# A graph network's edge sweeps: transpose, product and picks moved to other places in a chunk's order

**Profiler page.** One profiled execution on the slowest core, in us unless ns is written; L12 is line 12 of the kernel. 1 busy time (PEld: TensorE's weight loads), 2 busy tenths in 40 slices (PEclk: granted clock), 3 DMA queues, 4 the chain that ended last, 5 costly groups with the idle time before them and its releaser, 6 DMA issues.

```text
span 11535.2 us, 169234 instructions
## 1 busy us (share of the span) xinstructions
PE 9721.3 (84%) x49910; PEld 8201.2 (71%) x49910; DVE 6803.4 (59%) x9993; ACT 7027.0 (61%) x7283; POOL 8151.3 (71%) x8404
## 2 busy tenths in 40 slices
PE   4888888888188888888866888888887699999994
PEld 3777777777067777777755777777775588888884
DVE  5666666666166666666655666666665344444442
ACT  2666666666056666666634666666664577777772
POOL 6777777777657777777765777777776677777776
PEclk8999999999599999999988999999998899999997
DMA  3333333333133333333323333333332122222221
GB/s 97 104 98 104 100 102 104 98 104 98 25 105 105 98 103 98 104 102 99 104 66 91 105 99 103 104 98 104 98 104 78 40 59 53 59 59 54 57 59 25
DMA packets 430013, 1000.58 MB, mean 87 GB/s; under 512 B 168672, under 2 KB 268225, under 8 KB 397976
## 3 DMA queue, kind: packets, MB, share of 16 engines
q0 software_dynamic: 268800, 464.14, 17.8%
q1 hardware_dynamic: 161176, 536.02, 13.3%
HBM read 869.94 MB, written 129.62 MB: 87 GB/s over the span
## 4 chain that ended last, share of the span: by engine, by line
issue 37%; PE 27%; POOL 18%; ACT 12%; ACTq 2%; DMA 1%; DVE 1%; POOLq 0%; DVEq 0%; SPq 0%
PE pY L681 19%; POOL gathered L515 18%; ACT hot_key L567 6%; PE pY L702 5%; PE pY L683 2%; ACT apart L562 2%; ACT flags L775 2%; ACT not_near L578 1%; ACTq L209 1%; ACT pe_attr L766 1%; ACT xeT L753 1%; ACTq L211 1%; PE pY L432 1%; ACT pT L768 1%; DMA edge_w<-in_edge_w 0%
## 5 line engine op out<-in xcount | busy, mean ns | idle before, releaser
L681 PE MATMUL pY<-part,hot_key 128*128 128x400 f32 x40672 | 8579.9, 363 | 157.7 <-ACT not_near L578 92.9
L681 PEld LDWEIGHTS pY<-part,hot_key 128*128 128x128 f32 x40672 | 7399.7, 189 | 285.1 <-issue 97.3
L515 POOL DMA_INDIRECT gathered<-conv_table,idx x5952 | 5820.3, 978 | 2463.4 <-issue 1827.9
L814 DVE TENSOR_REDUCE xe<-pY 128x16 f32<-128x400 f32 x5084 | 2884.5, 569 | 3212.0 <-PE pY L683 3207.3
L562 ACT ACTIVATE apart<-key_pair,zone_lane 128x1408 f16<-128x1408 f16 x1984 | 2798.2, 1457 | 428.5 <-PE pY L683 195.8
L567 ACT ACTIVATE hot_key<-apart 128x1408 fp32r<-128x1408 f16 x1984 | 2610.3, 1363 | 0.0
L515 POOL DMA_INDIRECT gathered<-max_table,idx x1860 | 1760.3, 946 | 611.0 <-issue 566.8
L683 PE MATMUL pY<-near_mask,not_near 128*128 128x400 bf16 x5084 | 1744.6, 343 | 0.0
L895 DVE TENSOR_REDUCE msg<-gathered 128x256 f32<-128x2304 f32 x744 | 1561.8, 2099 | 13.0
L753 ACT COPY xeT<-pT 80x128 f32<-80x128 f32 x744 | 193.0, 259 | 1964.4 <-PE pT L692 1964.4
L702 PE MATMUL pY<-edge_w,xeT 80*128 80x432 f32 (+1 forms) x2976 | 1060.7, 478 | 322.0 <-ACT xeT L753 322.0
(11 more groups left out here) (125 smaller groups left out, 1551.4 us busy)
## 6 DMA issues: line engine op xcount, KB each, us to landing
key_pair<-key_rows SPq DMA_DIRECT2D x248, 1408.0 KB, 6.7
scanned<-run_pair SPq DMA_DIRECT2D x248, 416.0 KB
gathered<-conv_table,idx POOLq DMA_INDIRECT x5952
attr_pair<-in_attr SPq DMA_DIRECT2D x186, 208.0 KB, 2.5
gathered<-max_table,idx POOLq DMA_INDIRECT x1860, 2.3
conv_table<-gathered SPq DMA_DIRECT2D x24, 504.0 KB, 3.3
conv_table<-rows SPq DMA_DIRECT2D x18, 504.0 KB, 3.4
gathered<-scanned,idx POOLq DMA_INDIRECT x392, 2.3
```

Of the source, the lines that this page charges most:

```text
L515: e.indirect_dma_start(out=G[s][:, t, 0:width], out_offset=None, in_=table[:, :], in_offset=bass.IndirectOffsetOnAxis(ap=idx[s][:, t:t + 1 ...
L681: e.matmul(pG[bank], hot_key[s][:, z, at:at + P], part[:, z * NEAR:(z + 1) * NEAR, :], start=(z == 0 and k == 0), stop=False)
L814: e.tensor_reduce(xe[s][:, j * D:(j + 1) * D], pG[j % BANKS].rearrange("p (r d) -> p d r", d=D), AX.X, ALU.max).then_inc(s_pick.sem, 1)
```

**Old kernel.**

| | us |
|---|---|
| median of 3 runs | 11537.06 (11536.31 to 11539.17) |
| the profiled execution's own time | 11536.99 |
| its span in the profile | 11535.2 |
| TensorE busy | 9721.3 (84%) |
| GpSimd busy | 8151.3 (71%) |
| ScalarE busy | 7027.0 (61%) |
| VectorE busy | 6803.4 (59%) |

**Reference program.**

```python
def _nnconv(x, src, dst, edge_attr, ew, eb, rw, rb):
    W = (edge_attr @ ew + eb).reshape(edge_attr.shape[0], x.shape[1], rw.shape[1])
    xj = x[src]
    msg = jnp.einsum('ei,eio->eo', xj, W)
    agg = jax.ops.segment_sum(msg, dst, num_segments=x.shape[0])
    return agg + x @ rw + rb
...
for i in range(N_LAYERS - 1):                       # N_LAYERS = 3
    h = _nnconv(h, src, dst, edge_attr, edge_w[i], edge_b[i], root_w[i], root_b[i])
    h = _batchnorm(h, bn_gamma[i], bn_beta[i])
    h = jax.nn.relu(h)
h = _nnconv(h, src, dst, edge_attr, edge_w[-1], edge_b[-1], root_w[-1], root_b[-1])
...
msg = inputs[src] * timestamp                       # second network
h = jax.ops.segment_max(msg, dst, num_segments=inputs.shape[0])
```

**Patch.** TensorE's transpose of a chunk's first lot comes one tile later, with its product, and the second product comes behind all four head tiles of the next chunk. ScalarE copies the first transpose ahead of the factors and flags, and the second one between the first two hot maps and the others. VectorE picks the next chunk's tiles 2 and 3 inside its next body, around the reduction of the gathered rows, not at the end of the body before.

```diff
             def pe_body(e, c1, c2):
-                for j in range(HEAD, HEAD + 3):
+                for j in range(HEAD, HEAD + 4):
                     pe_step(e, c1, j)
                 pe_turn(e, c1, 0)
-                pe_step(e, c1, HEAD + 3)
+                pe_step(e, c1, HEAD + 4)
                 pe_product(e, c1, 0)
-                for j in range(HEAD + 4, tp):
+                for j in range(HEAD + 5, tp):
                     pe_step(e, c1, j)
                 if c2 is not None:
                     pe_hots(e, c2)
@@
                 pe_turn(e, c1, 1)
                 if c2 is not None:
-                    pe_step(e, c2, 2)
+                    for j in range(2, HEAD):
+                        pe_step(e, c2, j)
                 pe_product(e, c1, 1)
-                if c2 is not None:
-                    pe_step(e, c2, 3)
@@
             def act_body(e, c, c1, c3):
+                act_turn(e, c1, 0)
                 act_factors(e, c1)
                 act_flags(e, c1)
-                act_turn(e, c1, 0)
                 if c is not None:
                     act_store(e, c)
+                if c3 is not None:
+
+                    gate(e, "act", s_gath, number(c1) * tp + (tp + b_gath))
+                    hots_begin(e, keyed, *c3, b_abs)
                 act_turn(e, c1, 1)
                 if c3 is not None:
-
-                    gate(e, "act", s_gath, number(c1) * tp + (tp + b_gath))
-                    hots_begin(e, keyed, *c3, b_abs)
                     hots_end(e, *c3, b_abs)
@@ body, max sweep
                     m_g = mark(tt(e, rows_of(0, tg), g[:, 0:tg, 0:D], by[:, 0:tg, :], ALU.mult))
+                    next_picks(2)
                     need(m_g)
                     pool_columns_read()
-                    next_picks(4)
+                    next_picks(3, 4)
@@ body, convolution
                     m_g = mark(tt(e, g4[:, 0:tg, :, 0:EF], g4[:, 0:tg, :, 0:EF],
                                   factors.unsqueeze(2).to_broadcast([P, tg, D, EF]), ALU.mult))
+                    next_picks(2)
                     need(m_g)
                     m_tg = total(0, tg)
+                    next_picks(3)
                     need(m_tg)
                     pool_columns_read()
                     next_picks(4)
@@ end of body
                 next_picks(*range(9, tp))
-                head_picks(0, 1, 2, 3)
+                head_picks(0, 1)
@@ vec, ahead of the loop
-                for j in range(HEAD):
+                for j in range(2):
                     pick(e, (0, 1), j)
```

More of the change, by code:

```diff
@@ L785, in act_body @@
             def act_body(e, c, c1, c3):
+                act_turn(e, c1, 0)
                 act_factors(e, c1)
                 act_flags(e, c1)
-                act_turn(e, c1, 0)
                 if c is not None:
                     act_store(e, c)
-                act_turn(e, c1, 1)
                 if c3 is not None:
@@ L795, in act_body @@
                     hots_begin(e, keyed, *c3, b_abs)
+                act_turn(e, c1, 1)
+                if c3 is not None:
                     hots_end(e, *c3, b_abs)
```

**Estimate beforehand.** In the convolutions GpSimd's gathers were to bind at 20.56 us a chunk once TensorE's two waits went: 1.29 us less in 372 chunks, 480 us, with nothing from the max sweep, giving 11060 us, range 10920 to 11220.

**Effect.** The edit saved 4.5% of the run time.

The changed kernel takes 11019.49 us (11017.71 to 11022.28, 8 runs) beside 11538.16 us (11536.31 to 11542.1, 8 runs) before: a ratio of 0.955, 95% interval 0.954 to 0.9561, 519 us less.

A forecast was written before the change was run, and what follows sets the result against it.

The forecast's parts named there:

- TensorE stood nearest to the limit: Convolution sweeps: TensorE is the nearest limit, stopping 1.37 us at the first transpose and 0.87 us at the product; both waits go.
- other picks: VectorE's picks in the new order, at old durations, come 3 us or more before the tiles that reuse their banks.
- GpSimd binds next: Convolutions after the change: GpSimd's 16 gathers a chunk take 20.56 us, more than TensorE's 19.6 us, so they set the pace.
- its floor: GpSimd's time per convolution chunk: 16 gathers at 978 ns and 0.307 us of issue each, 20.56 us.
- The convolutions' gain: Chunks go from 21.85 to 20.56 us, 1.29 us less in each of 372 chunks, 480 us.
- the max sweep gains nothing: Max sweep: 15 gathers at 946 ns and 0.305 us are 18.8 us, its chunk is 18.82 us; no gain.
- TensorE has 19.6 us of work in a chunk: Convolution chunk of 21.85 us without the waits of 1.37 and 0.87 us leaves TensorE 19.6 us of work.
- ScalarE's second copy just fits behind two hot maps: Second copy stands behind two maps and their ends, 5.5 us, with 6.8 us available before the product.

**Why the prediction was right.**

The kernel was predicted at 11060 us (10920 to 11220) and took 11019.49 us.

The main cause: before, a convolution's chunk took 21.86 us, the time once round a ring of TensorE and ScalarE; the new orders bring this ring below the time of GpSimd's gathers, which then set the pace, at 20.35 us a chunk. The ring is a chunk's first product, four tiles and its second transpose on TensorE, then on ScalarE, in the order of its program, the copy of that transpose, the hot maps, the factors and flags and the next chunk's first copy, for which that chunk's first product waits. The chain of waits of the kernel before, once round (start, us, what):

```profile
2008.58 1.47 PE pY L702 x4
...
2016.64 0.12 PE pT L692
...
2018.82 0.14 ACT apart L562
...
2030.21 0.17 ACT xeT L753
...
2030.49 1.47 PE pY L702 x4
```

That GpSimd is the limit after the change is shown from two sides. TensorE's new order alone, with the other engines' orders as they were, brought 11529 to 11090 us, and GpSimd then had 65% of the chain of waits. And with one gather of sixteen left out of each convolution chunk, the changed kernel fell from 11019 to 10565 us, 1.22 us a chunk.

That the ring was the limit before is read from the chain; no run took away one of its waits alone. An estimate from the rows fits it: TensorE's new order leaves three tiles of 1.65 us between the product and the second transpose where there were four, 21.86 - 1.65 = 20.2 us, and with that order alone two such transposes came 20.22 us apart (2000.88 to 2021.10), less than the 20.7 us of GpSimd's chunk there.

Point by point:

- That TensorE stood nearest to the limit, and lost 1.37 us a chunk at the first transpose for VectorE's fifth pick (the last of the five reductions that take the tiles' values out of PSUM) and 0.87 us at the product for ScalarE's copy, was half right. Both waits went, and the transpose and the product now follow at once; For other picks, which the prediction had 3 us ahead of the tiles that need them, TensorE now waits some 0.8 us a chunk: VectorE comes late, as it waits 3.79 us for the gathers. But the two waits were not what the chunk paid for. VectorE has no piece in the round above, so the wait for the pick lay beside the chain. And with TensorE's new order alone the product still waited for the copy, 0.75 us in most chunks, and yet 439 us came.
- That GpSimd binds next was right, but its floor, 16 gathers of 978 ns and 0.307 us of issue each, was mis-sized in two ways that partly cancel. The prediction took the mean gather of before as fixed, and it left out the 0.30 us of issue (idle time with no releaser) at each chunk's first gather, which the trace of before counts as wait for VectorE's index. With it the floor would have been 20.56 + 0.30 = 20.86 us. In the changed kernel a gather takes 948 ns, which gives back 16 x 0.03 = 0.48 us a chunk; measured, a chunk takes 20.35 us. The convolutions' gain, predicted as 480 us, was 564 us.
- That the max sweep gains nothing missed a loss: it grew by 50 us, 2326.2 to 2376.0. The shorter gathers of the convolutions and the longer ones here are one mechanism, which stood in no term of the prediction. A gather that starts while VectorE's scan runs (the running sum or maximum over the chunk's messages, one a chunk) takes longer by what is left of the scan, less some 0.18 us. In the convolutions the change moved the scan off such a start, and in the max sweep onto one. Putting the max sweep's picks back gave 10950 us, and its mean gather went from 973 to 945 ns. With the picks put back in every sweep, the convolutions' gathers were busy 137 us more than that, and the kernel took 11086.6 us, 136.6 us more than 10950. So the moved picks were worth having for the place that they give the scan, not for TensorE's fifth pick. The convolutions gained 84 us more than predicted and the max sweep lost 50; that these nearly cancel is luck.
- That TensorE has 19.6 us of work in a chunk was too high: 19.1 us where it set the pace, with 15 gathers. The prediction took off only the idle time that the rows print. From the start of the tile's last matmul to the start of the product is 0.18 us when nothing waits, and was 2008.58 - 2007.37 = 1.21 us before: 1.03 us lost, not 0.87. For the transpose it was 2005.72 - 2004.01 = 1.71 us, 1.53 us lost, not 1.37. The printed idle begins only at the modelled end of a matmul that would have overlapped the next one. The size did no harm here, since GpSimd's 20.35 us came first.
- That ScalarE's second copy just fits behind two hot maps was right, and of no weight: with ScalarE's order put back the kernel took 11017 us, the same. The product then waited 0.94 us, inside the 1.2 us that TensorE has to spare. TensorE's order is not needed either where the other two are new: with it put back, 11034 us. So more than one of the orders lets GpSimd's gathers set the pace or comes near it. The picks alone, and ScalarE's order alone, were not tried.

The rows of the kernel before, in a convolution, that these points are read from: the last matmuls of the tiles ahead of the transpose at 2005.72 and of the product at 2008.58, then the scan and a gather:

```profile
2004.01 0.34 PE L683 MATMUL pY<-near_mask,not_near 128*128 128x400 bf16 x1
...
2007.37 0.34 PE L683 MATMUL pY<-near_mask,not_near 128*128 128x400 bf16 x1
...
2009.47 1.01 DVE L918 TENSOR_TENSOR_SCAN rows<-flags,msg 128x416 f32<-128x416 bf16 x1
2009.69 1.55 POOL L515 DMA_INDIRECT gathered<-conv_table,idx  x1 [0.30 <-issue]
```

The scan (TENSOR_TENSOR_SCAN) ends at 2010.48, 0.79 us after the gather's start, and the gather takes 1.55 instead of 0.94 us, 0.61 more. In the max sweep after the change 0.62 us are left and 0.44 are added; in a convolution with VectorE's picks put back in every sweep, 0.83 and 0.64. Where a gather is under way when the scan starts, neither is longer.

It is not the scan alone. In the kernel before, between two sweeps, a VectorE multiply with both inputs in SBUF holds a gather of another table in the same way, 1.29 us left and 1.16 added:

```profile
3050.15 1.79 DVE L1109 TENSOR_TENSOR carry_hi<-head_hi,carry 128x1568 f32<-128x1568 f32 x1
3050.65 2.11 POOL L515 DMA_INDIRECT gathered<-scanned,idx  x1 [0.30 <-issue]
```

VectorE's multiply of the gathered rows takes its second input from PSUM; in the changed kernel a gather that starts inside it, at 2015.66, takes 0.94 us.

The Trainium skill, "SBUF — State Buffer", section "Who interferes with whom", says that a VectorE instruction with two inputs in SBUF contends with a GpSimd instruction that reads SBUF, and that the one issued first makes the other wait. This scan has both inputs, flags and messages, in SBUF. The trace agrees for the later gather (0.61 us added), which waits for all but 0.18 us of what is left of the scan. It shows no wait the other way: a scan that starts inside a gather takes 1.01 us as elsewhere. Which port it is, no run here shows.

**What to carry to other kernels.**

Before a wait on the busiest engine is priced, look whether it lies on the chain of waits: of TensorE's two, the longer one (1.37 us) did not. Then work out the next engine's own floor in that stage, here 16 gathers of 0.95 us with 0.30 us of issue each and the stand told below, 20.3 us; only the difference to it can be had by lifting waits, and once it is reached, lifting more of them is worth nothing. Size a wait by the distance from start to start, beside a place where the same two instructions follow each other freely, not by the printed idle time. Where an engine with evenly spaced instructions is the limit, look at what its longest instances overlap with (here VectorE's scan over the start of a gather): with the scan elsewhere, one sweep took 50 us less and three took 137 us less.

**What the runs showed of the hardware.**

In the convolutions with 16 gathers a chunk, before and after, GpSimd stands 2.1 to 2.2 us instead of the usual 0.30 before one gather in every 112, with nothing that the profile shows as releaser (in the kernel before at 2030.96, 2.23 us). In the max sweep, with 15 gathers a chunk, no such wait is longer than 0.3 us. With 15 gathers a chunk in the convolutions the stand was gone there too. It costs about 1.85/7 = 0.26 us a chunk where GpSimd sets the pace; its cause stays open.
